# Neighbour counts: the low one-hots in two halves around the high ones, TensorE waiting for each half

**Profiler page.** How to read it: one execution, slowest core, us unless ns; L and a number is a source line. 1 busy time by engine, 2 the same in 40 slices (tenths; PEclk the granted TensorE clock), 3 DMA queues, 4 the chain that set the end, 5 groups by cost and what they waited for, 6 DMA issues and landing times. The chain is left out here.

```text
span 3141.3 us, 52301 instructions
## 1 busy us (share of the span) xinstructions
PE 2320.9 (74%) x16353; PEld 1731.3 (55%) x16353; DVE 1947.9 (62%) x4244; ACT 926.8 (30%) x1591; POOL 2096.6 (67%) x2094
## 2 busy tenths in 40 slices
PE   2788753888888888888885996477766677666773
PEld 1444442655655565555653765466655566555663
DVE  7887787988888888888852227323344433444335
ACT  1433302333333333333320112132233222332222
POOL 0134361777777777777776777577777777777774
PEclk7999956899999999999996996588888888888887
DMA  7512411111111111111115220311222222222221
GB/s 200 176 40 74 51 41 19 35 39 36 32 41 34 37 31 41 37 37 30 38 30 130 61 61 10 63 32 35 44 39 40 38 40 44 39 40 39 44 40 42
DMA packets 193505, 155.55 MB, mean 50 GB/s; under 512 B 95679, under 2 KB 167740, under 8 KB 193231
## 3 DMA queue, kind: packets, MB, share of 16 engines
q1 hardware_dynamic: 116399, 102.27, 12.8%
q0 software_dynamic: 67776, 43.36, 8.3%
q10 hardware_dynamic: 9216, 8.58, 0.9%
HBM read 121.90 MB, written 40.21 MB: 52 GB/s over the span
## 5 line engine op out<-in xcount | busy, mean ns | idle before, releaser
L1003 POOL DMA_INDIRECT router_src_sorted<-edge_src,edge_place x768 | 858.6, 1118 | 268.8 <-issue 247.7
L1609 POOL DMA_INDIRECT gather_rows<-router_table,gather_index x800 | 781.3, 977 | 244.6 <-issue 243.5
L1212 PE MATMUL ps_sums<-x_parts,counts 128*128 128x512 f16 x2450 | 632.4, 398 | 1.7 <-DVE sums L1115 1.7
L1640 PE MATMUL ps_hidden<-x1n_cols,w_sb 128*128 128x256 f32 (+1 forms) x1600 | 402.5, 417 | 298.0 <-ACT hidden L1676 292.0
L1640 PEld LDWEIGHTS ps_hidden<-x1n_cols,w_sb 128*128 128x128 f32 x1600 | 336.0, 215 | 360.7 <-ACT hidden L1676 301.0
L1163 ACT CAST counts<-ps_counts 128x800 f16<-128x800 f32 x400 | 329.3, 825 | 508.1 <-PE ps_counts L1200 502.2
L1212 PEld LDWEIGHTS ps_sums<-x_parts,counts 128*128 128x128 f16 x2450 | 313.9, 142 | 153.7 <-issue 32.4
L1727 DVE TENSOR_TENSOR slot_scores<-node_rows,slot_mask 128x328 f32<-128x328 f32 (+1 forms) x25 | 12.5, 498 | 590.0 <-DMA node_rows<-router_rows_sorted,router_starts 589.9
L1200 PE MATMUL ps_counts<-high_onehot,low_onehot 128*128 128x100 bf16 x3200 | 225.7, 217 | 180.6 <-DVE high_onehot L62 177.4
L1655 PE MATMUL ps_expert_out<-w_sb,hidden 128*128 128x256 f32 x1568 | 356.7, 381 | 0.0
L1655 PEld LDWEIGHTS ps_expert_out<-w_sb,hidden 128*128 128x128 f32 x1568 | 299.4, 191 | 50.7
(11 more groups left out here) (295 smaller groups left out, 3696.0 us busy)
## 6 DMA issues: line engine op xcount, KB each, us to landing
dst_low_spread<-router_dst_low SPq DMA_DIRECT2D x128, 256.0 KB
gather_rows<-router_table,gather_index POOLq DMA_INDIRECT x800
router_src_sorted<-edge_src,edge_place POOLq DMA_INDIRECT x768
router_rows_sorted<-gather_rows SPq DMA_DIRECT2D x50, 160.0 KB, 1.8
neighbour_sum<-sums SPq DMA_DIRECT2D x50, 128.0 KB, 2.8
xn_table<-x_rows SPq DMA_DIRECT2D x7, 896.0 KB
x_rows<-x_padded ACTq DMA_DIRECT2D x7, 896.0 KB
neigh_rows<-neighbour_sum SPq DMA_DIRECT2D x49, 128.0 KB
```

Of the source, the lines that this page charges most:

```text
L1003: nc.gpsimd.indirect_dma_start(SL, bass.IndirectOffsetOnAxis(ap=at_, axis=0), what, None, bounds_check=CHUNKS * ROWS - 1, oob_is_err=False ...
L1212: mm = nc.tensor.matmul(pm[:, j, :], at[:, q, :, j * HB + k], xhl[:, k, :], start=k == 0, stop=k == NB - 1)
L1609: nc.gpsimd.indirect_dma_start(row_buf[:, q, j, :], None, TAB, bass.IndirectOffsetOnAxis(ap=ix[:, c, j:j + 1], axis=0)).then_inc(got[q], 16)
L1640: mm = nc.tensor.matmul(phid[:, g % 4, (t % 2) * W * P:(t % 2) * W * P + n], w1s[:, k, t // FT, (t % FT) * P:(t % FT + 1) * P], XT[:, k, m ...
```

**Timings so far.**

| | before |
|---|---|
| median of 3 executions | 3154.16 us (3150.46 to 3155.49) |
| the profiled execution, its own time | 3143.06 us |
| its span in the trace | 3141.3 us |
| busy: TensorE matmul, VectorE, GpSimd, ScalarE | 2320.9, 1947.9, 2096.6, 926.8 us |
| low one-hots, 128x2048, 200 operations | 249.6 us busy |
| high one-hots, 64x800, 400 operations | 226.2 us busy |
| matmuls of the counts, 3200 | 225.7 us busy, 180.6 us idle before them |

**Computes.**

```python
src, dst = adjacency_coo_matrix
neigh_sum = jax.ops.segment_sum(input_matrix[src], dst, num_segments=N_NODES)
neigh_mean = neigh_sum / jnp.maximum(deg, 1.0)[:, None]
h = jnp.concatenate([input_matrix, neigh_mean], axis=-1)
out = jax.nn.relu(h @ W + b)
...
# router: edge_index has 131072 edges, and the loops
e = jax.nn.leaky_relu(a_src[src] + a_dst[dst], negative_slope=0.2)
...
msg = h[src] * alpha[:, :, None]
agg = jax.ops.segment_sum(msg, dst, num_segments=M)
```

**Modification.** The operation that writes the 16 low one-hots of a set (128 x 2048 elements) becomes two of 8 one-hots each (128 x 1024): the first stands where it stood, the second behind the two operations that write the high one-hots. A set now counts four steps on the semaphore instead of three. TensorE waits before an even round for three of them (the low ones of its own half, and all the high ones), and before an odd round, where it did not wait at all, for the fourth.

```diff
                         if after(m, 1) or g >= 2:
                             hold(dve, s["cnt_ps"], m * ROUNDS + 2 * (g - 1))
                         ids = lambda t, a, b: t[a:b, bass.ds(m, 1), g * 2 * G:(g + 1) * 2 * G, :].rearrange("p a b c -> p (a b) c")
-                        one_hot(nc, ohl[:, u, :, :], ids(lot, 0, P), iol[:, :]).then_inc(s["oh"], 1)
+                        one_hot(nc, ohl[:, u, 0:G, :], ids(lot, 0, P)[:, 0:G, :], iol[:, :]).then_inc(s["oh"], 1)
                         for j in range(2):
                             a, b = j * SLOT, (j + 1) * SLOT
                             one_hot(nc, ohh[a:b, u, :, j * HB:(j + 1) * HB], ids(hit, a, b), iol[a:b, 0:HB]).then_inc(s["oh"], 1)
+                        one_hot(nc, ohl[:, u, G:2 * G, :], ids(lot, 0, P)[:, G:2 * G, :], iol[:, :]).then_inc(s["oh"], 1)
                     return body
...
                 def build(g):
                     def body(m, q, h):
-                        if g % 2 == 0:
-                            hold(pe, s["oh"], (m * (ROUNDS // 2) + (g // 2)) * 3 + 3)
+                        hold(pe, s["oh"], (m * (ROUNDS // 2) + (g // 2)) * 4 + 3 + g % 2)
                         if after(m, 1) or g >= 2:
                             hold(pe, s["cnt_ok"], m * ROUNDS + (g - 1))
```

**After the run.** The kernel needs nearly the same time, 0.36% more.

| | before | after |
|---|---|---|
| median of 20 executions each | 3155.06 us | 3166.86 us |
| after / before, 95% interval | | 1.0036 (1.0027 to 1.0046) |
| the profiled execution, its own time; its span | 3143.06; 3141.3 us | 3158.98; 3157.3 us |
| 23 pairs, from the first sums at 603.2 (602.3) to the last in the loop at 1622.5 (1634.7) | 1019.3 us | 1032.4 us |
| first scatter of the next phase | 1668.1 | 1679.8 |

The change made the kernel slower by 0.36%, 11.8 us by the medians. The traces agree on where: the next phase begins 11.7 us later, and the 23 pairs that make up most of the phase take 13.1 us more. Each trace is of one execution, and the 20 executions of the kernel before lie between 3144.84 and 3160.57 us, so a few microseconds between two traces say little; what repeats in every pair says more.

The account below looks back on a forecast made before the run. VectorE, almost gapless, was taken not to set the pace alone, as TensorE stops twice a pair. The gain of 17 us over 24 pairs, capped by GpSimd, was taken as 13: 3154.2 - 13 = 3141 us, 8 in 10 between 3133 and 3156.

Parts of the forecast that it names:

- A pair would be 0.7 us shorter: In the phase's pairs, the second stop and with it the pair end 0.7 us earlier, 17 us over 24 pairs.
- the second stop: TensorE's wait at 1031.17 us, 1.95 us long: the sixth set's own first half adds 0.56 us, ending it 0.7 us earlier.
- The first step: At the pair's start TensorE gets its first half, and so begins, 0.56 us earlier.
- The added half operations lie under TensorE's work: In VectorE's sets the added second halves, +0.12 us a set, eight sets a pair, are hidden under TensorE's work.
- GpSimd's scatters cap the gain: At the phase's end GpSimd waited 15.7 us; with scatters at 1118 ns some 12 us can be had, if shorter all 17.
- The strongest way to the other side: VectorE sets the pace, 200 extra operations at 0.12 us paid, or scatters stretch 2%: about 3165 us; slower given 0.10.

**Why the prediction was wrong.**

**The main cause: VectorE's loop outgrew what stays loaded of its code.** The prediction counted an added operation at its duration and not as code. The 16 extra operations in a turn of the loop over two pairs bring 16 address instructions with them: 343 instructions became 375. At each of ten jumps of the loop VectorE then stood still for about 2.8 us, 28.1 us in all, with no other engine as the cause, and its instruction queue moved 116 packets instead of 64. The changed kernel took 3166.86 us, where the kernel before took 3155.06. The kernel before with as many filler instructions, and nothing else, showed the same ten stops (28.7 us) and took 3181.65 us, 1.0091 of the 3153.16 us that the kernel before took beside it. The changed kernel with the loop merely moved by 91 instructions had none and took 3150.39 us; moved by 150 it had them again and took 3178.62 us. In the trace the 23 pairs of the phase took 1019.3 us before, 1032.4 changed, and 1015.3 changed and moved by 91: the stops cost 17.1 us, more than the 13.1 us by which the changed kernel is slower there.

That ten stops of 28.1 us cost only 17.1 goes with TensorE's clock, which the next part comes to. In the changed kernel TensorE ran at half its clock for only 3.4 us after it set in in five of the last ten pairs without a jump (43.2 to 43.6 us long), and for 2.6 to 3.1 us in five of the ten behind a jump (45.6 to 45.9 us; the other five had 5.5 to 5.8 us and took 47.2 to 47.6). Moved by 91, each of the last 20 pairs had more than 5 us of it and took 44.0 us or more.

The Trainium skill (Runtime: NRT & Kernel Launch, Instruction fetch mechanics) has the mechanism: "A taken branch whose target isn't in the current 2-page window forces a DMA fetch of the target page before execution can continue". The ten stops agree with it. Its size of a block, 256 instructions in 16 KiB, does not agree with VectorE's queue: the packets are of 8 KB, and in the changed loop they came near instructions 94, 217 and 350, some 128 apart. With edges where these packets put them, blocks of 256, two at a time, would have stopped either the changed loop or the one moved by 150, not both; blocks of 128, of which a loop may touch three, fit every loop that was run. The measurement decides. That the edges of the blocks lie where this rule wants them is inferred from the runs, not seen.

**A pair would be 0.7 us shorter: this failed even without the stops.** The prediction let TensorE's 0.56 us of lead at the pair's start pass on to VectorE through the look-up, and added as much at the second stop; 24 pairs gave 17 us, of which it took 13. With the loop moved by 91, so that the stops for code were gone, the 23 pairs gained 4.0 us, and nearly all of it in the first three. The other 20 gained nothing. Their means in us, from the starts and idle times of the matmuls of the counts:

| | before | changed, moved by 91 |
|---|---|---|
| from the sums to TensorE's start | 3.49 | 2.97 |
| from there to its second stop | 24.07 | 24.49 |
| the second stop | 2.00 | 1.93 |
| from there to the next sums | 14.81 | 14.98 |
| the pair | 44.37 | 44.37 |
| of it at half the clock, after TensorE's start | 4.01 | 5.53 |

The first step came true: TensorE starts 0.52 us sooner. Then the lead was lost, most of it before the second stop, and that stop shrank by 0.07 us, not by the 0.56 that was added for it. A pair of before, and one of the changed kernel with its loop moved by 91, from the sums to the third round of counts:

```profile
1001.52 0.76 DVE L1115 SCALAR_TENSOR_TENSOR sums<-ps_sums,sum_high 128x256 f32<-128x256 f32 x2 [2.00 <-ACT sum_high L1172]
1005.17 0.83 PE L1200 MATMUL ps_counts<-high_onehot,low_onehot 128*128 128x100 bf16 x8 [4.78 <-DVE high_onehot L62]
...
1011.02 0.52 PE L1200 MATMUL ps_counts<-high_onehot,low_onehot 128*128 128x100 bf16 x8
```

```profile
1003.39 0.76 DVE L1118 SCALAR_TENSOR_TENSOR sums<-ps_sums,sum_high 128x256 f32<-128x256 f32 x2 [1.46 <-ACT sum_high L1175]
1006.48 0.82 PE L1202 MATMUL ps_counts<-high_onehot,low_onehot 128*128 128x100 bf16 x8 [4.22 <-DVE high_onehot L62]
...
1013.04 0.52 PE L1202 MATMUL ps_counts<-high_onehot,low_onehot 128*128 128x100 bf16 x8
```

TensorE starts 3.09 us after the sums instead of 3.65, but reaches the third round after 9.65 us instead of 9.50. It doesn't stop in between; it is slower. The granted clock in stretches of 2 us (columns: length and TensorE's busy us, its matmuls, clock, DMA share, GB/s), of before and then of the changed kernel moved by 91:

```profile
1006.00:1008.00 2.00, 2.00 (x6) 0.50 0.80 197
1008.00:1010.00 2.00, 2.00 (x15) 0.70 0.06 10
1010.00:1012.00 2.00, 2.00 (x38) 1.00 0.06 19
```

```profile
1008.00:1010.00 2.00, 2.00 (x10) 0.50 0.85 208
1010.00:1012.00 2.00, 2.00 (x12) 0.51 0.03 2
1012.00:1014.00 2.00, 2.00 (x38) 1.00 0.08 21
```

After the stop TensorE is granted half its speed (1.2 instead of 2.4 GHz). Before, the full clock was back about 4 us after it set in again; here it took 5.5 us.

Pairs whose clock came back as soon kept the lead. In five of the last 20 pairs of before TensorE ran at half its clock for only 3.4 us after it set in, and they took 44.0 to 44.1 us; five of the changed kernel with the same 3.4 us took 43.2 to 43.6, 0.6 us less in the mean, close to the forecast 0.7. Such a pair of before, one of the changed kernel, and a usual one of the kernel moved by 91 (columns as above, over the whole pair):

```profile
1401.00:1445.00 44.00, 37.35 (x391) 0.96 0.15 36
```

```profile
1411.10:1454.30 43.20, 37.28 (x391) 0.96 0.15 39
```

```profile
1402.70:1447.00 44.30, 38.35 (x391) 0.92 0.15 37
```

So the forecast gain was near the right size for pairs with the same clock, though their second stop, too, was only 0.1 us shorter; what the prediction left out is that a sooner start can meet a longer stretch at half the clock. This rests on rows compared within traces; no run held the clock fixed.

**The added half operations lie under TensorE's work: wrong for the most part.** With the loop moved by 91 and TensorE made to wait for whole sets, the split alone made the 23 pairs 29.5 us longer than before, 1.3 us a pair. Some 0.5 us of that is a second fall of the clock in eight of the last 20 pairs; the other 0.8 us stand against eight more operations at 0.15 us, 1.2 in all. With the early hand-over, the stretch behind the second stop, at full clock, still took 14.98 us instead of 14.81. The early hand-over, worth 33.5 us between the two kernels that differ only in it, brought hardly more than its operations cost.

**GpSimd's scatters cap the gain: wrong, but it never came to matter.** They became shorter, 1076 ns in the mean instead of 1118, and GpSimd was through 61.5 us before the next phase instead of 15.7. The prediction had left this open. VectorE's shorter operations are a likely reason, but not the only one: in the kernel before with filler, whose operations are the old ones, the mean from 640 to 1600 us fell from 1120 to 1093 ns as well. Neither was tested by itself.

**The strongest way to the other side**, VectorE's added operations paid in full or scatters stretched by 2%, gave 3165 us; measured were 3166.86. The nearness is luck. The stops for code were not in it; the added operations are one side of a sum that came out even once the stops were gone; and the scatters became shorter, not longer.

**What to carry to other kernels.**

Count the instructions that a change adds to a loop, the ones for addresses and waits too, and not only their durations: here 32 more in a body of 343 cost 17 us, and where the loop begins decided whether they cost anything much. An idle time that ends with "issue" at the head of every turn, together with more packets on an instruction queue, is the sign; filler of the same length in the old kernel proves it, and moving the loop takes it away. A lead of half a microsecond behind a stop of 4 us can be worth nothing when the engine comes back at half its clock and stays there longer.

**What the runs showed of the hardware that was not expected.**

- VectorE's code comes in packets of 8 KB, in the changed loop near instructions 94, 217 and 350, with three more around the jump. The loop moved by 91 ran on without a stop; the changed one and the one moved by 150 stopped 2.7 to 3.1 us at each jump. Blocks of 128 instructions, three of which stay loaded, fit all the loops. TensorE's code comes in packets of 16 KB.
- A stop can cost more than itself, or less. In the kernel before with filler its pairs are 3.2 us longer for 2.9 us of stop; in the changed kernel ten stops of 28.1 us cost 17.1.
- In the changed kernel the pairs behind a jump take 45.6 to 45.9 us or 47.2 to 47.6, mostly in turn. In one of the first kind (from 1003.35 us) TensorE's granted clock is 0.50 for 2.9 us after its start, in one of the second (from 1092.63 us) for 5.7 us.
- At the end of the phase before, where VectorE waited 8.2 us, 91 instructions of satisfied waits made the wait 10.4 us and 150 made it 16.2: by these two about 0.1 us an instruction, most of it hidden in the wait.
